# The first image and its embedding weights in three transfers instead of two, the last of them asked for behind the first's landing

## Chip, cores, metric

The kernel runs on the 8 cores of one Trainium2 chip. The batch is split: each core computes 4 of the 32 images, with all weights for itself, and no core talks to another. The metric is the device time of the slowest core, in microseconds (us). Images are counted from 0 on each core, as in the code: image 0 is the first of a core's four.

## What is computed

Per image: 14 x 14 patches of 768 numbers are embedded into 192 columns, a class token and 128 rows of text are added (325 tokens), and one transformer block follows.

```
hidden = einsum('npd,hd->nph', patchify(x), W_lin) + b_lin
h = concatenate([cls, hidden, txt], axis=1)
h = h + attn(layernorm(h), qkv_w, c_proj_w)
h = h + ffn(layernorm(h), ...)
```

`attn` is causal attention with 12 heads of 16, RMS norm and rotation of q and k. `ffn` is a shared expert and the two best of three routed ones (inner size 384), weighted by a sigmoid router. All of it is in 4-byte floats.

## The kernel before

Every engine has its own program, written out by hand in the order of its instructions; semaphores join them. The four images go through a pipeline of three stages (embedding and QKV, attention, FFN), and the start of it, image 0 up to its QKV, has nothing else to run beside.

**Data of the start.** The host packs the embedding weights (192 columns) and image 0's patches (197 columns, the first one zero for the class token) side by side. The embedding sums over KT = 6 slabs of 128 rows. `first` holds on each partition two halves: three slabs of weights, then three slabs of the image, 597 kB (583.5 KB) per half. Both lie in the SBUF buffer `once`. Later, image 3 is loaded over image 0's places in that buffer (`own_x`, line 531).

**SyncE** (lines 503 to 532) asks for all loads, in this order: the two halves of `first` (lines 514, 515), the constants (516; biases, identity, mask, rotation), the four pieces of text 0 (512), the raw rows of the QKV and projection weights (519), image 1 (520), text 1, image 2 (522), text 2, four parts of the FFN weights (527, 529), then, once image 0 is embedded, image 3 (531) and text 3. Up to text 0 nothing is waited for; there it waits for a memset of VectorE. All of these transfers run on one queue, spread over 16 DMA engines.

**TensorE** begins with a few matmuls on a buffer of ones (`WARM_COLS`), then `embed_halves` (line 609): for each half, when it has landed, three slabs into the accumulator of tokens 0 to 127 and three into that of tokens 128 to 196. A matmul on plain 4-byte floats shows as two records, so each half is 12 records. Then follow four more matmuls on ones (`LOAD_STEPS`), the wait for image 1, `embed_tile` for image 1's first tile, the turning of image 0's normalised rows into columns (`norm1_turn`, line 574 in the profile), image 1's second tile, and image 0's QKV (`project_qkv`, 30 matmuls, ten for each of three tiles of tokens). All matmuls are put out by the helper in line 570.

**Image 0's chain.** When the last embedding matmul is done and text 0 and the constants are there, VectorE adds the biases (`first_sum`, line 1627) and takes the moments (1634 to 1639), GpSimd makes the inverse root (1436 to 1442), ScalarE scales the rows into `wide` (1168, 1159), and TensorE turns them. Before that ScalarE rounds the raw rows of weights to their high parts (`wa_hi`, `wb`, `wr`), as soon as these have landed, and VectorE takes the low parts behind the moments; QKV needs them.

Of the kernel before, what the change touches and what calls it, by code (L numbers as in the profile page):

```python
# [21 lines left out]
CORES, IMAGES = 8, 32  # L22
BATCH, CHANNELS, IMAGE = IMAGES // CORES, 3, 224
# [5 lines left out]
TXT, DIM = 128, 192  # L29
# [12 lines left out]
P = 128  # L42
H = 64
KT = PATCH_DIM // P
TILES = 3
SEEN = 1 + PATCHES
# [31 lines left out]
C_SIN = C_COS + TILES * HEAD_DIM // 2  # L78
C_ROUTER = C_SIN + TILES * HEAD_DIM
C_COLS = C_ROUTER + EXPERTS  # L80
HALF_KT = KT // 2
HALF_COLS = HALF_KT * (DIM + SEEN)

CHUNKS = INNER // P
UNITS = FFNS * CHUNKS
# [86 lines left out]
def build(nc, first, x_cols, txt, w_rows, w_ffn, w_down, constants, out):  # L172
    with ExitStack() as ctx:
        def sb(name, shape, dt=F32):
            return ctx.enter_context(nc.sbuf_tensor(name, shape, dt))
# [4 lines left out]
        def f32(view):  # L180
            return view.bitcast(F32)
# [9 lines left out]
        hidden = sb("hidden", [P, P], F32R)  # L191
        power = sb("power", [P, 3, TILES])
        once = sb("once", [P, KT * DIM + KT * SEEN])
        halves = once[:].rearrange("p (j c) -> p j c", c=HALF_COLS)
        own_x = halves[:, :, HALF_KT * DIM:]
        wa_hi = sb("wa_hi", [P, W_ROWS], F32R)
        wa_lo = sb("wa_lo", [P, W_ROWS], F32R)
        wb = sb("wb", [P, W_ROWS], F32R)
# [49 lines left out]
        s_x = [ctx.enter_context(nc.semaphore(f"image_{b}_loaded")) for b in range(BATCH)]  # L248
# [4 lines left out]
        s_main = ctx.enter_context(nc.semaphore("n1_main_applied"))  # L253
        s_ffn_high = ctx.enter_context(nc.semaphore("ffn_high"))
        s_v1 = ctx.enter_context(nc.semaphore("second_v_evicted"))
        s_half = [ctx.enter_context(nc.semaphore(f"embed_half_{j}_loaded")) for j in range(2)]
        s_rows = ctx.enter_context(nc.semaphore("raw_rows_loaded"))
        s_ffn = [ctx.enter_context(nc.semaphore(f"raw_ffn_{j}_loaded")) for j in range(SPLIT_PARTS)]
        s_down = ctx.enter_context(nc.semaphore("raw_down_loaded"))
# [204 lines left out]

        def w_tok_part(j):

            at = j % HALF_KT * DIM
            return halves[:, j // HALF_KT, at:at + DIM]


        def x_part(b, j, cols):

            if b in apart_x:
                return apart_x[b][:, j, cols]
            at = HALF_KT * DIM + j % HALF_KT * SEEN
            return halves[:, j // HALF_KT, at + cols.start:at + cols.stop]

        def q_doubled_at(m, b):

# [13 lines left out]
        def doublings():  # L493

            return ((0, 1, (1, 2)), (2, GROUPS, (PAIRS, PAIRS)))
# [4 lines left out]
        def turns(turn):  # L500

            for i in range(1, BATCH + 1):
                turn(i, i < BATCH, i + 1 < BATCH, i < BATCH, True)

        @block.sync
        def _(sp):

            def load_text(b):

                for at, to in zip(TEXT_AT, TEXT_AT[1:]):  # L510
                    into = h0[SEEN1 + at:SEEN1 + to, b, 1, :] if to <= TXT1 else h0[at - TXT1:to - TXT1, b, 2, :]
                    sp.dma_start(into, txt[b, at:to, :]).then_inc(s_txt[b], 16)

            sp.dma_start(halves[:, 0], first[:, 0]).then_inc(s_half[0], 16)
            sp.dma_start(halves[:, 1], first[:, 1]).then_inc(s_half[1], 16)
            sp.dma_start(const[:], constants).then_inc(s_const, 16)
            sp.wait_ge(s_clear, 1)
            load_text(0)
            sp.dma_start(raw_rows, w_rows).then_inc(s_rows, 16)
            sp.dma_start(apart_x[1], x_cols[0]).then_inc(s_x[1], 16)  # L520
            load_text(1)
            sp.dma_start(apart_x[2], x_cols[1]).then_inc(s_x[2], 16)
            load_text(2)
            for j in range(SPLIT_PARTS):
                at, to = SPLIT_AT[j], SPLIT_AT[j + 1]
                if to <= RAW_IN_HT:
                    sp.dma_start(raw_in_ht[:, at:to], w_ffn[:, at:to]).then_inc(s_ffn[j], 16)
                else:
                    sp.dma_start(raw_apart[:, at - RAW_IN_HT:to - RAW_IN_HT], w_ffn[:, at:to]).then_inc(s_ffn[j], 16)
            sp.wait_ge(s_first_embedded, 1)  # L530
            sp.dma_start(own_x, x_cols[2].rearrange("p (j k) c -> p j (k c)", j=2)).then_inc(s_x[3], 16)
            load_text(3)


            def double_k(m, pairs, b):

                kept, done = m % 2, k_doubled[m].sem
                sp.dma_start(f32(kt[1 - kept:P:4, pairs, :]), f32(kt[kept + 2:P:4, pairs, :])).then_inc(done, 16)
                sp.dma_start(f32(kt[3 - kept:P:4, pairs, :]), f32(kt[kept:P:4, pairs, :])).then_inc(done, 16)


            def start_double_k(b):

                for first, groups, ends in doublings():
                    sp.wait_ge(kt_kept.sem, kt_kept.at(b, groups))
                    for m, end in zip((first, first + 1), ends):
                        double_k(m, slice(m, end, 2), b)


            def turn(i, D, L, A, F):  # L550
                b1, b2, b3 = i + 1, i, i - 1
                if A and i > 1:
                    start_double_k(b2)
                if F:
                    sp.wait_ge(summed.sem, summed.at(b3, SUMS - 1))
                    sp.dma_start(out[b3, 0:2 * P, :].rearrange("(t p) d -> p t d", p=P), o[:, 0:2, :]).then_inc(stored.sem, 16)
                    sp.wait_ge(summed.sem, summed.at(b3, SUMS))
                    sp.dma_start(out[b3, 2 * P:TOKENS, :], o[0:REAL2, 2, :]).then_inc(stored.sem, 16)

            start_double_k(0)  # L560
            start_double_k(1)
            sp.dma_start(w_down_s[:], w_down).then_inc(s_down, 16)
            turns(turn)
            sp.wait_ge(stored.sem, stored.at(BATCH - 1, 32))

        @block.tensor
        def _(pe):

            def mm(dst, lhs, rhs, first, last):
                return nc.tensor.matmul(dst, lhs, rhs, start=first, stop=last)  # L570
# [29 lines left out]
            def embed_tile(b, bank, t):  # L600

                n = (P, SEEN1)[t]
                for j in range(KT):
                    last = mm(ps[0:n, bank, t * DIM:(t + 1) * DIM], x_part(b, j, slice(t * P, t * P + n)),
                              w_tok_part(j), j == 0, j == KT - 1)
                return last


            def embed_halves():

                for j, loaded in enumerate(s_half):
                    pe.wait_ge(loaded, 16)
                    for t, n in enumerate((P, SEEN1)):
                        for i in range(j * HALF_KT, (j + 1) * HALF_KT):
                            last = mm(ps[0:n, EMBED_BANK + t, 0:DIM], x_part(0, i, slice(t * P, t * P + n)),
                                      w_tok_part(i), i == 0, i == KT - 1)
                last.then_inc(s_first_embedded, 1)
# [438 lines left out]
            def embed_last(part):  # L1056

                t, n = part // 4, (P, SEEN1)[part // 4]
                for j in range(part % 4 * KT // 4, (part % 4 + 1) * KT // 4):
                    last = mm(ps[0:n, START_EMBED_BANK[3], t * DIM:(t + 1) * DIM], x_part(3, j, slice(t * P, t * P + n)),  # L1060
                              w_tok_part(j), j == 0, j == KT - 1)
                if part == 7:
                    last.then_inc(s_first_embedded, 1)
# [19 lines left out]
            for n in WARM_COLS:  # L1083
                mm(ps[:, WARM_BANK[0], 0:n], ones[:, 0:P], ones[:, 0:n], True, True)
            pe.wait_ge(s_clear, 2)
            embed_halves()
            for n in range(LOAD_STEPS):
                mm(ps[:, WARM_BANK[0], 0:512], ones[:, 0:P], ones[:, 0:512], True, True)
            pe.wait_ge(s_clear, 3)
# [988 lines left out]
```

## Time and profile before

| what | us |
|---|---|
| timed runs before: median (lowest to highest of 3) | 241.19 (241.03 to 241.46) |
| the profiled execution's own time | 239.64 |
| its span on the slowest core (core 3) | 237.7 |
| span of the cores | 235.0 to 237.7 |
| TensorE matmul busy, core 3 | 225.9 (95%) |
| VectorE / ScalarE / GpSimd busy, core 3 | 163.3 / 129.3 / 95.7 |

The profile is of one execution; times in it are microseconds from the span's start on the core named. A busy TensorE is not one at its peak, as its records overlap. PE is TensorE's matmuls, DVE is VectorE, ACT is ScalarE, POOL is GpSimd, SP is SyncE; SPq are the issues of DMAs on SyncE. A DMA's landing is when its semaphore is complete. KB are 1024 bytes, kB and GB/s count in thousands.

### The profile page before, as it was taken

To read this page: it belongs to the slowest core of one execution; us is meant where nothing else is said; L and a number is where in the kernel's file an instruction comes from. 1 tells how busy PE (TensorE), PEld (TensorE's weight loads), DVE (VectorE), ACT (ScalarE), POOL (GpSimd) and SP (SyncE) were. 2 spreads that over 40 slices of the span, in tenths; PEclk is the share of its full clock that TensorE was granted. 3 is DMA by queue.
4 is the path that set the end of the run, shared out by engine and by line. 5 is a ranking of instruction groups with operands and counts; after the bars stand their busy time and mean duration, and the time that the engine had idled before them with its cause. 6 is when DMAs were issued, how large, how long until landed. Compare 5 with 4: busy or idle time off the path is not lost.

```text
span 237.7 us, 4669 instructions; the slowest of 8 cores (235.0 to 237.7 us)
## 1 busy us (share of the span) xinstructions
PE 225.9 (95%) x1769; PEld 201.2 (85%) x1769; DVE 163.3 (69%) x451; ACT 129.3 (54%) x268; POOL 95.7 (40%) x144
## 2 busy tenths in 40 slices
PE   4899999989999999999999999999999999999994
PEld 1768979869797887999978879999888698999994
DVE  6047999958659864799855548798555467456694
ACT  2044869766838874553857844456666412266500
POOL 7020206013947740263395511643655202039920
PEclk9999999999999999999999999999999999999999
DMA  6999705001450000000340000002400000100001
GB/s 139 296 304 307 254 1 141 32 3 39 129 204 0 0 3 1 3 0 0 92 121 0 4 0 4 0 0 79 134 0 3 3 0 0 46 0 0 0 4 42
DMA packets 7030, 14.19 MB, mean 60 GB/s; under 512 B 1484, under 2 KB 4832, under 8 KB 6880
## 3 DMA queue, kind: packets, MB, share of 16 engines
q1 hardware_dynamic: 5984, 11.89, 16.0%
q0 software_dynamic: 1024, 2.00, 3.5%
q8 instruction: 14, 0.23, 0.4%
q14 instruction: 8, 0.07, 0.1%
HBM read 8.89 MB, written 1.00 MB: 42 GB/s over the span
## 4 chain that ended last, share of the span: by engine, by line
PE 78%; DVE 7%; ACT 6%; DMA 4%; issue 2%; POOL 2%; DVEq 0%; ACTq 0%; POOLq 0%
PE ps L570 73%; PE ps L574 4%; DMA once<-in_first 2%; DMA qt_up<-qt_up 1%; ACT probs L1188 1%; ACT wide L1168 1%; DVE qk_split L1714 1%; PE ps L894 1%; ACT qt_up L1159 1%; ACT qt L1159 1%; DVE stats L1634 1%; POOL rstd L1438 1%; DVE rotated L1708 1%; ACT once L1176 1%; ACT wf L1159 1%
## 5 line engine op out<-in xcount | busy, mean ns | idle before, releaser
L570 PE MATMUL ps<-xt,wf 128*128 128x326 f32 (+1 forms) x480 | 81.6, 326 | 1.1 <-ACT qt_up L1159 0.6
L570 PEld LDWEIGHTS ps<-xt,wf 128*128 128x128 f32 (+1 forms) x480 | 68.8, 188 | 7.7 <-issue 4.1
L1566 DVE SCALAR_TENSOR_TENSOR once<-once,ps 128x326 f32<-128x326 f32 x48 | 23.6, 492 | 30.8 <-ACT once L1176 30.7
L570 PE MATMUL ps<-w_down_s,ht 128*128 128x192 f32 (+1 forms) x228 | 39.9, 328 | 0.0
L1188 ACT ACTIVATE probs<-ps 128x792 f32<-128x792 f32 (+1 forms) x48 | 31.4, 668 | 15.1 <-PE ps L570 14.7
L570 PEld LDWEIGHTS ps<-w_down_s,ht 128*128 128x128 f32 (+1 forms) x228 | 35.0, 175 | 1.4
L1176 ACT ACTIVATE once<-ps 128x326 f32<-128x326 f32 x48 | 21.2, 442 | 21.1 <-PE ps L570 20.9
L1573 DVE TENSOR_TENSOR ht<-once,ps 128x326 f32<-128x326 f32 x48 | 23.8, 495 | 1.6
L1430 POOL TENSOR_TENSOR probs<-probs,const 128x512 f32<-128x512 f32 x17 | 20.2, 1190 | 11.2 <-ACT probs L1188 11.1
L1168 ACT ACTIVATE wide<-h,rstd 128x192 f32<-128x192 f32 (+1 forms) x30 | 14.4, 519 | 10.6 <-POOL rstd L1442 10.5
L489 POOL DMA_DIRECT2D qt<-qt x16 | 8.9, 557 | 26.9 <-ACT qt_up L1159 25.7
L570 PE MATMUL ps<-qt,kt 128*128 128x198 f32 (+4 forms) x72 | 16.9, 272 | 1.2 <-ACT probs L1188 0.7
L570 PE MATMUL ps<-qt_up,kt 128*128 128x198 f32 (+5 forms) x73 | 16.6, 264 | 0.0
L1436 POOL TENSOR_TENSOR rstd<-mean_var,power 128x3 f32<-128x3 f32 x8 | 1.6, 198 | 35.2 <-DVE mean_var L1639 35.1
L570 PE MATMUL ps<-probs,v_ones 128*32 128x326 f32 (+2 forms) x288 | 14.0, 334 | 0.0
L570 PE MATMUL ps<-wa_hi,xt 128*128 128x288 f32 (+1 forms) x48 | 13.9, 305 | 0.1
L570 PEld LDWEIGHTS ps<-qt,kt 128*128 128x128 f32 (+3 forms) x72 | 11.6, 171 | 2.2 <-ACT probs L1188 1.4
L1159 ACT ACTIVATE rotated<-ps 128x384 f32<-128x384 f32 (+1 forms) x16 | 7.6, 474 | 9.9 <-PE ps L570 9.9
L570 PEld LDWEIGHTS ps<-probs,v_ones 128*32 128x32 f32 (+1 forms) x288 | 8.0, 109 | 5.8 <-issue 1.1
L570 PE MATMUL ps<-once 128*128 128x192 f32 (+1 forms) x48 | 11.0, 384 | 1.8 <-DMA once<-in_first 1.8
L570 PEld LDWEIGHTS ps<-qt_up,kt 128*128 128x128 f32 (+3 forms) x73 | 11.8, 171 | 0.0
L570 PEld LDWEIGHTS ps<-once 128*128 128x128 f32 (+1 forms) x48 | 8.7, 199 | 3.3 <-issue 2.5
(182 smaller groups left out, 436.5 us busy)
## 6 DMA issues: line engine op xcount, KB each, us to landing
ht<-in_w_ffn SPq DMA_DIRECT2D x2, 768.0 KB, 10.1
raw_apart<-in_w_ffn SPq DMA_DIRECT2D x2, 768.0 KB, 14.1
kt<-kt SPq DMA_DIRECT2D x16, 81.5 KB, 2.7
probs<-in_x_cols SPq DMA_DIRECT2D x2, 591.0 KB, 9.6
once<-in_first SPq DMA_DIRECT2D x2, 583.5 KB, 6.8
w_down_s<-in_w_down SPq DMA_DIRECT2D x1, 1152.0 KB, 7.5
probs<-in_w_rows SPq DMA_DIRECT2D x1, 772.0 KB, 8.1
out<-o SPq DMA_DIRECT2D x4, 192.0 KB
```

Source lines behind the costliest of these rows:

```text
L489: queue.dma_start(f32(q[row + 1 - kept:row + H:2, pairs, :]), f32(q[row + kept:row + H:2, pairs, :])).then_inc(done, 16)
L570: return nc.tensor.matmul(dst, lhs, rhs, start=first, stop=last)
L574: return nc.tensor.transpose(dst, src, ident[0:n, 0:n])
L894: return nc.tensor.transpose(ps[:, bank, tile_cols(t)].bitcast(F32R), x, ident_r[0:c, 0:c])
L1159: return nc.scalar.activation(dst, src, ACT.Copy)
L1168: return nc.scalar.activation(dst, src, ACT.Identity, bias=coef[:, 3, t:t + 1], scale=coef[:, 0, t:t + 1])
L1176: nc.scalar.activation(tanh_g[:, k % 2, :], ps[:, unit_banks(k, b)[0], 0:COLS], ACT.Tanh, scale=0.5).then_inc(tanh_done.sem, 1)
L1188: nc.scalar.activation(dst, src, ACT.Exp, scale=ATTN_SCALE / ROOT_GAIN ** 2).then_inc(exp_done.sem, 1)
L1430: nc.gpsimd.tensor_tensor(d, d, shaped(causal[:], [[0, 2], [0, 2], [1, P]]), ALU.mult).then_inc(masked.sem, 1)
L1438: nc.gpsimd.tensor_tensor(coef[:, 0, :], coef[:, 1, :], power[:, 1, :], ALU.pow).then_inc(root.sem, 1)
L1566: v.scalar_tensor_tensor(out=gated[:, k % 2, :], in0=tanh_g[:, k % 2, :], scalar=1.0, in1=ps[:, unit_banks(k, b)[0], 0:COLS], op0=ALU.add, ...
L1573: v.tensor_tensor(ht[:, k, :], gated[:, k % 2, :], ps[:, unit_banks(k, b)[1], 0:COLS], ALU.mult).then_inc(h_ready.sem, 1)
```

## The change

The six slabs are packed in three pieces of two slabs each (weights, then image; 389 KB or 398 kB per piece) instead of two of three. SyncE asks for pieces 0 and 1 at once, then waits until piece 0 has landed, and only then asks for piece 2 and for everything behind it. TensorE waits for each piece and runs its eight records; the matmuls as such, their number and their accumulators stay. Image 3's load into the same places is split in three runs per partition instead of two.

```diff
+PIECES = 3
+PIECE_KT = KT // PIECES
+PIECE_COLS = PIECE_KT * (DIM + SEEN)
...
-            sp.dma_start(halves[:, 0], first[:, 0]).then_inc(s_half[0], 16)
-            sp.dma_start(halves[:, 1], first[:, 1]).then_inc(s_half[1], 16)
+            for j, loaded in enumerate(s_piece):
+                if j == PIECES - 1:
+                    sp.wait_ge(s_piece[0], 16)
+                sp.dma_start(pieces[:, j], first[:, j]).then_inc(loaded, 16)
             sp.dma_start(const[:], constants).then_inc(s_const, 16)
             sp.wait_ge(s_clear, 1)
             load_text(0)
...
-            sp.dma_start(own_x, x_cols[2].rearrange("p (j k) c -> p j (k c)", j=2)).then_inc(s_x[3], 16)
+            sp.dma_start(own_x, x_cols[2].rearrange("p (j k) c -> p j (k c)", j=PIECES)).then_inc(s_x[3], 16)
...
-            def embed_halves():
-
-                for j, loaded in enumerate(s_half):
+            def embed_pieces():
+
+                for j, loaded in enumerate(s_piece):
                     pe.wait_ge(loaded, 16)
                     for t, n in enumerate((P, SEEN1)):
-                        for i in range(j * HALF_KT, (j + 1) * HALF_KT):
+                        for i in range(j * PIECE_KT, (j + 1) * PIECE_KT):
```

SyncE's program at its start, before. `once<-in_first` are the halves, `h<-in_txt` the texts, `probs<-in_w_rows` the raw rows of weights, `probs<-in_x_cols` image 1 (and, further on, image 2); what a row waits for is in brackets.

```order
L514 DMA once<-in_first 128x1167
L515 DMA once<-in_first 128x1167
L516 DMA const<-in_constants 128x715
L512 DMA h<-in_txt 48x192 [waits buffers_cleared]
...
L519 DMA probs<-in_w_rows 128x1544
L520 DMA probs<-in_x_cols 128x1182
```

The same place in the changed kernel:

```order
L518 DMA once<-in_first 128x778 x2
L518 DMA once<-in_first 128x778 [waits embed_piece_0_loaded]
L519 DMA const<-in_constants 128x715
L513 DMA h<-in_txt 48x192 [waits buffers_cleared]
...
L522 DMA probs<-in_w_rows 128x1544
L523 DMA probs<-in_x_cols 128x1182
```

The order of the loads is the same; a third transfer of the first data has come in, and with it the wait, which now stands ahead of the constants, the text, the rows and image 1.

TensorE at its start, before: the matmuls on ones, the embedding of image 0 (`once`), the matmuls on ones again, image 1.

```order
L570 MATMUL ps<-once 128x192 [waits embed_half_0_loaded,buffers_cleared]
L570 MATMUL ps<-once 128x192 x2
L570 MATMUL ps<-once 69x192 x3
L570 MATMUL ps<-once 128x192 [waits embed_half_1_loaded]
L570 MATMUL ps<-once 128x192 x2
L570 MATMUL ps<-once 69x192 x3
L570 MATMUL ps<-v_ones 128x512 x4
L570 MATMUL ps<-once,probs 128x192 [waits image_1_loaded,buffers_cleared]
```

And in the changed kernel:

```order
L573 MATMUL ps<-once 128x192 [waits embed_piece_0_loaded,buffers_cleared]
L573 MATMUL ps<-once 128x192
L573 MATMUL ps<-once 69x192 x2
L573 MATMUL ps<-once 128x192 [waits embed_piece_1_loaded]
L573 MATMUL ps<-once 128x192
L573 MATMUL ps<-once 69x192 x2
L573 MATMUL ps<-once 128x192 [waits embed_piece_2_loaded]
L573 MATMUL ps<-once 128x192
L573 MATMUL ps<-once 69x192 x2
L573 MATMUL ps<-v_ones 128x512 x4
L573 MATMUL ps<-once,probs 128x192 [waits image_1_loaded,buffers_cleared]
```

The twelve matmuls come in three groups with a wait ahead of each, instead of two; what follows them is the same.

## Rows read from the trace of the kernel before

**Rows 1.** The cores: span of each, and its mean granted TensorE clock.

```profile
core 0: 235.4 us, clock 1.000
...
core 3: 237.7 us, clock 1.000
```

**Rows 2.** Chain of waits on core 3: start us, us, what.

```profile
0.74 5.81 DMA once<-in_first
...
6.68 6.15 PE ps L570 x24
...
12.93 0.63 DVE h L1627 x2
...
16.74 1.43 ACT wide L1168 x3
...
18.70 0.76 PE ps L574 x6
19.46 5.94 PE ps L570 x42
```

**Rows 3.** Chain of waits on core 0, from 4.71 to 23.4 us.

```profile
4.71 9.84 DMA probs<-in_x_cols
...
14.69 2.19 PE ps L570 x12
...
17.45 5.95 PE ps L570 x42
```

**Rows 4.** Timeline of core 3: start us, us, instruction, count, idle before and releaser.

```profile
2.14 2.95 SPq L512 DMA_DIRECT2D h<-in_txt  x4
...
5.55 0.65 SPq L520 DMA_DIRECT2D probs<-in_x_cols  x1
...
6.68 6.13 PE L570 MATMUL ps<-once 128*128 128x192 f32 x24 [1.82 <-DMA once<-in_first]
...
13.25 0.84 ACT L1159 ACTIVATE wa_hi<-probs 128x768 fp32r<-128x768 f32 x1 [11.02 <-DMA probs<-in_w_rows]
```

**Rows 5.** DMA issues of core 3, half 0, half 1, image 1: KB, us to landing.

```profile
once<-in_first SPq DMA_DIRECT2D x1, 583.5 KB, 5.8
...
once<-in_first SPq DMA_DIRECT2D x1, 583.5 KB, 7.7
...
probs<-in_x_cols SPq DMA_DIRECT2D x1, 591.0 KB, 10.2
```

**Rows 6.** DMA issue of core 0's half 0.

```profile
once<-in_first SPq DMA_DIRECT2D x1, 583.5 KB, 4.0
```

**Rows 7.** Timeline of core 0, SyncE's text 0 and TensorE's half 0.

```profile
2.15 2.12 SPq L512 DMA_DIRECT2D h<-in_txt  x4
...
4.85 2.19 PE L570 MATMUL ps<-once 128*128 128x192 f32 x12
```

**Rows 8.** Windows of core 3, matmuls on `once`: busy us, count, granted clock, DMA.

```profile
6.70:10.30 3.60, 3.60 (x11) 1.00 0.98 314
10.90:12.60 1.70, 1.70 (x12) 1.00 0.94 274
```

**Rows 9.** Windows of core 3: TensorE, clock, share of the DMA engines, GB/s.

```profile
0.70:1.80 1.10, 0.00 (x0) 1.00 0.00 0
...
1.80:6.55 4.75, 2.93 (x4) 1.00 0.93 201
1.80:15.70 13.90, 11.94 (x36) 1.00 0.96 269
9.10:13.60 4.50, 4.50 (x21) 1.00 1.00 308
```

**Rows 10.** Window of core 0 up to the landing of half 0.

```profile
1.80:4.72 2.92, 2.78 (x4) 1.00 0.96 283
```

**Rows 11.** Page, DMA issues: the doubling of k's rows, a small transfer.

```profile
kt<-kt SPq DMA_DIRECT2D x16, 81.5 KB, 2.7
```

**Rows 12.** Instructions on `ht`: ScalarE's first reading of the FFN weights.

```profile
L1159 ACT ACTIVATE wf<-ht x1: 1470/1470/1470, 28.1 to 28.1; 128x1536 fp32r<-128x1536 f32 x1
```

More of the change, by code:

```diff
@@ L80 @@
 C_COLS = C_ROUTER + EXPERTS
-HALF_KT = KT // 2
-HALF_COLS = HALF_KT * (DIM + SEEN)
+PIECES = 3
+PIECE_KT = KT // PIECES
+PIECE_COLS = PIECE_KT * (DIM + SEEN)
 CHUNKS = INNER // P
@@ L193, in build @@
         once = sb("once", [P, KT * DIM + KT * SEEN])
-        halves = once[:].rearrange("p (j c) -> p j c", c=HALF_COLS)
-        own_x = halves[:, :, HALF_KT * DIM:]
+        pieces = once[:].rearrange("p (j c) -> p j c", c=PIECE_COLS)
+        own_x = pieces[:, :, PIECE_KT * DIM:]
         wa_hi = sb("wa_hi", [P, W_ROWS], F32R)
@@ L255, in build @@
         s_v1 = ctx.enter_context(nc.semaphore("second_v_evicted"))
-        s_half = [ctx.enter_context(nc.semaphore(f"embed_half_{j}_loaded")) for j in range(2)]
+        s_piece = [ctx.enter_context(nc.semaphore(f"embed_piece_{j}_loaded")) for j in range(PIECES)]
         s_rows = ctx.enter_context(nc.semaphore("raw_rows_loaded"))
@@ L465, in w_tok_part @@
         def w_tok_part(j):
-            at = j % HALF_KT * DIM
-            return halves[:, j // HALF_KT, at:at + DIM]
+            at = j % PIECE_KT * DIM
+            return pieces[:, j // PIECE_KT, at:at + DIM]
         def x_part(b, j, cols):
@@ L474, in x_part @@
                 return apart_x[b][:, j, cols]
-            at = HALF_KT * DIM + j % HALF_KT * SEEN
-            return halves[:, j // HALF_KT, at + cols.start:at + cols.stop]
+            at = PIECE_KT * DIM + j % PIECE_KT * SEEN
+            return pieces[:, j // PIECE_KT, at + cols.start:at + cols.stop]
         def q_doubled_at(m, b):
@@ L1085, in _ @@
             pe.wait_ge(s_clear, 2)
-            embed_halves()
+            embed_pieces()
             for n in range(LOAD_STEPS):
@@ L2062 @@
                                 rot_sin.reshape(P, -1), b_router], axis=1)
-    w_tok, x_cols = w_tok.reshape(P, 2, HALF_KT * DIM), x_cols.reshape(CORES, BATCH, P, KT, SEEN)
-    firsts = [np.concatenate([w_tok, x_cols[c, 0].reshape(P, 2, HALF_KT * SEEN)], axis=2) for c in range(CORES)]
+    w_tok, x_cols = w_tok.reshape(P, PIECES, PIECE_KT * DIM), x_cols.reshape(CORES, BATCH, P, KT, SEEN)
+    firsts = [np.concatenate([w_tok, x_cols[c, 0].reshape(P, PIECES, PIECE_KT * SEEN)], axis=2) for c in range(CORES)]
     shared = {"w_rows": w_rows, "w_ffn": w_ffn, "w_down": w_down, "constants": constants}
```

## Prediction

> **What bounds the kernel now.** I began with the cores, because the time is that of the slowest one: core 3, the slowest, ends at 237.7 us, core 0 at 235.4 [rows 1]; the others lie near or between these two. The profiled execution took 239.64 us beside its span of 237.7, so 1.9 us lie around the span; the median of the timed runs, 241.19, is 1.55 above it. The sum below is made against the profiled execution and carried to the median as a difference.
>
> Next I read the chain of waits. On core 3, the slowest, it is: first half of the embedding data, landing at 6.55; TensorE over both halves to 12.83; the sums, moments and roots of image 0 to 18.56; then TensorE without a break to 25.40 (0.76 turning image 0, 5.94 on the rest of image 1 and QKV) [rows 2]. On core 0 it is another: image 1 lands at 14.55, and TensorE runs from 14.69 to 23.40 without waiting, 2.19 us on image 1's first tile, then on the turning, the second tile and QKV [rows 3]. After that point both need the same: 237.7 − 25.40 = 212.3 us and 235.4 − 23.40 = 212.0. So **the end of the span is the end of image 0's QKV plus 212**, and that end is set by whichever comes last of two things:
> - image 1 landed, + 0.14, + 8.70 (core 0's 14.69 to 23.40);
> - image 0's chain, from its last embedding matmul.
>
> On core 3 image 1 landed at 5.55 + 10.2 = 15.75 us [rows 4, 5]; that alone would give 15.75 + 0.14 + 8.70 = 24.6. It ended at 25.40, because image 0's chain was late.
>
> Why late: TensorE idles 1.82 us behind its warm-up matmuls, which end at 4.86, and then 24 embedding matmuls take 6.13 us [rows 4]. On core 0 the first half lands 4.0 us behind its issue, at 4.7 [rows 6], and its twelve matmuls start at 4.85 and take 2.19 us [rows 7]. The granted-clock column reads 1.00 in both stretches of core 3, but it holds 11 matmuls in 3.60 us and then 12 in 1.70 us [rows 8]; I take the spacing, and read the level of 1.2 GHz up to about 10.5 and 2.4 GHz behind it. So core 3's embedding is bound by TensorE: its second half landed at 1.21 + 7.7 = 8.9 [rows 5].
>
> **The change part by part.**
>
> *First third.* It is 398 kB in place of 597. No byte moved before 1.80 us, 1.1 after the first issue [rows 9]; the half then took 5.8 − 1.1 = 4.7 us on core 3. Two thirds of that is 3.1: the third lands at 5.0. Bounds: 4.6 (398 kB at the 201 GB/s of the first microseconds [rows 9] end at 3.8, plus 0.8: core 0's half, 597 kB at its 283 GB/s [rows 10], ends at 3.9 and landed at 4.7), and 6.55 (no gain: in the 4.75 us before the half landed 955 kB were moved, so the engines work on transfers behind it too [rows 9]). I take 5.0: TensorE starts at 5.1 instead of 6.68, with a gap of 0.3 in place of 1.82.
>
> *Wait of SyncE.* Behind it stand the last third, the constants, four text transfers, the rows of weights, image 1, and the rest. From 5.05, with issue times as they are (half a microsecond each for the first two, 2.12 to 2.95 for four texts [rows 4, 7]), the rows are issued at 8.1 to 9.0, with first bytes 1.1 later, at 9.2 to 10.1, and image 1 half a microsecond behind, at 8.6 to 9.5 instead of 5.55. What the DMA engines themselves lose: the second third (398 kB) is queued before the wait, and the last third's bytes can come at 6.2, so about 0.5 us is lost there; the thirds, constants and texts together are as many bytes as before.
>
> *Image 1.* Rows and image 1 are 1396 kB; at 308 GB/s [rows 9] that is 4.5 us, ending at 13.7 to 14.6 on average; the landing lags the average by 0.8 (core 0's first half) to 1.7 us (core 3's: 597 kB at 201 GB/s end at 4.8, it landed at 6.55). Bounds 14.5 and 16.3, around today's 15.75. I take 15.75, no shift: before 15.70 core 3 moved 13.90 x 269 = 3739 kB [rows 9], though what is queued up to image 1 is only 3055, so 684 kB went to later transfers early; a later issue takes from those first.
>
> *Embedding.* The last third is as far behind in bytes as the second half was, so it lands at about 8.9 (bounds 8.2 and 9.9 by the same rates and lags). Eight matmuls follow: 1.4 us at the spacing of 2.4 GHz, 2.6 at 1.2 GHz. End 10.3 to 11.5, in place of 12.83. The texts are issued by 8.1 to 8.95 and small transfers of this trace need some 2.7 us from issue to landing [rows 11], so they are there at 10.8 to 11.7. Image 0's chain takes 18.70 − 12.93 = 5.77 us from there [rows 2]: 16.6 to 17.5.
>
> *TensorE.* Image 1's first tile ends at 15.75 + 0.14 + 2.19 = 18.1, behind that chain, so core 3 becomes what core 0 is. QKV ends at 24.6 instead of 25.40. **Sum: −0.8 us**. The slowest core then ends at 236.9, the execution at 238.8, and the median at **240.4**.
>
> *Costs at nothing.* The rows land at 12.6 to 14.4 by the same working; ScalarE rounds them in two operations of 0.84 [rows 4] and then needs 18.56 − 16.74 = 1.8 for the normalised image 0 [rows 2]: 17.9 at the worst, still before 18.1. If that cover went, each further microsecond would count. Image 2 (605 kB, 2.0 us at 308 GB/s) then lands near 18 and the first 786 kB of FFN weights near 21; TensorE takes up image 2 behind QKV, at 24.6, and ScalarE reads those weights at 28.1 [rows 12]. Image 3 now goes into three pieces per partition instead of two; it is wanted only behind image 0's scores. TensorE's matmuls are as many as before, in three groups of eight instead of two of twelve; GpSimd's queue is not touched. On fast cores the chain is already image 1's, so nothing is gained.
>
> By a rule of the Trainium skill this is the wrong direction: DMA: Bandwidth & Descriptors, Rules for kernel authors, says to issue a DMA early and wait on it late, and asks for 1 MiB or more per transfer. Its fit for one DMA (Anatomy of one DMA, about 2.0 us plus bytes over 436 GB/s, taken there on GpSimd's path) gives an estimated 2.9 us for a third asked alone, so 8.0 for the last one, and 3.4 for the first half, which needed 5.8 here. By the rule the sum would hold only the 3 us of later asking, and the end would be that of rival C.
>
> **The rivals.**
>
> *A. More is gained.* The timed runs are 1.55 us longer than the profiled one. If that is a slowest core whose embedding stays at 1.2 GHz longer still, image 0's chain is later there, image 1 is not, and the new kernel takes that off too: with two thirds of the difference, 0.8 + 1.0 = 1.8, 239.4. For: core 3 differs from core 0 by just this, and the level depends on what TensorE did before. Against: nothing shows the clock of the timed runs. Chance 0.17.
>
> *B. No change.* Image 1 lands 0.5 to 0.9 later on the slow cores (its upper bound, 16.3, is 0.55 later), and the new bound falls nearly where the old was: 241.1. For: SyncE's row of issues is 3 to 4 us late, and image 1 is now the only bound. The change also does nothing if the first third lands no earlier than the half did. Chance 0.24.
>
> *C. Slower.* The first third lands at 6.5 on a slow core, since the engines work on both thirds at once. The rows' first bytes then come at 10.8 to 11.6, image 1 ends on average at 15.3 to 16.1 and lands at 16.1 to 17.8; with 17.2, QKV ends at 26.0, +0.65: 241.85. It decides from an image 1 that lands later than 16.56. Against: two thirds of the bytes, with a third queued behind rather than 950 kB. Chance 0.14.
>
> **How the numbers follow.** The forecast (image 1 shifts by −0.4 to +0.35, gain 0.45 to 1.2) has 0.45. About 0.2%, 0.48 us, is what a measurement of this kernel can tell from no change: faster is the forecast nearly whole, with A: 0.60; B and the forecast's edge: 0.26; C: 0.14. The range takes in A and B whole and a little of C: 239.3 to 241.7; the forecast's own is 240.0 to 240.75.
>
> **What would show it.** Right: on core 3 and its like the first third lands near 5.0, the embedding ends before 11.6, TensorE then idles until image 1 has landed (no wait for ScalarE's normalised image ahead of the turning), image 1 lands at 15.75 within 0.4, and 212 us follow. Wrong: image 1 lands past 16.5, DMA engines idle between 8 and 10 us, or ScalarE's rounding of the rows ends last.

## The result, and the profile after

The changed kernel is slower: 242.75 us median (241.90 to 244.66, 7 runs) beside 241.19 (239.77 to 242.01, 7 runs) for the kernel before, a ratio of 1.0083 with a 95% interval of 1.0053 to 1.0113. The profiled execution took 243.26 us with a span of 241.5, against 239.64 and 237.7. Executions that were some per cent longer, with one or more cores at a low clock for much of the time, are left out of the ratios and of the medians in the table below, so that those of e4_fill8 rest on four of its 14 runs, those of e8_fill6 on eight of 12, those of e9_six on 11 of 12 and those of the other experiments on all of theirs.

The cores (span and mean granted clock; rows 1 are those of before):

```profile
core 0: 238.4 us, clock 0.999
...
core 3: 237.2 us, clock 0.998
core 4: 241.5 us, clock 0.986
core 5: 236.9 us, clock 0.998
```

Core 3, the slowest before, gained 0.5 us; the forecast gave it 0.8. Now another core ends last, 3.8 us later than core 3 did before, and its mean clock is the lowest. Its chain of waits (start us, us, what), to be laid beside [rows 2, 3]:

```profile
5.47 0.36 SPq L513
...
7.49 0.36 SPq L522
7.85 0.04 issue
7.89 9.87 DMA probs<-in_x_cols
17.76 0.14 issue
17.89 4.18 PE ps L573 x12
22.07 1.09 PE ps L577 x6
23.16 6.17 PE ps L573 x42
```

The chain is now SyncE's queue of issues, then image 1, then TensorE. Two things are new. Image 1 lands at 17.76; before, this core's matmuls on it began at 15.23, so it landed at 15.10, and that is 2.66 us. And what TensorE does from there to the end of QKV takes 29.33 − 17.89 = 11.44 us instead of the 8.70 of [rows 3], another 2.74. Both together are 5.4 us, and the core's span went from 235.9 to 241.5. What follows QKV took 212.0 to 212.8 us on all eight cores, as the prediction has it.

Why image 1 is late begins in SyncE's timeline on core 4 (start us, us, instruction, count):

```profile
0.74 4.15 SPq L518 DMA_DIRECT2D once<-in_first  x3
4.93 0.43 SPq L519 DMA_DIRECT2D const<-in_constants  x1
5.41 2.04 SPq L513 DMA_DIRECT2D h<-in_txt  x4
7.49 0.36 SPq L522 DMA_DIRECT2D probs<-in_w_rows  x1
7.89 0.43 SPq L523 DMA_DIRECT2D probs<-in_x_cols  x1
```

The three thirds take until 4.89, since the third one waits for the first. Then come the constants and four small texts, and the rows of weights, 4.93 before, are asked for at 7.49, image 1 at 7.89 instead of 5.34. What the DMA engines did meanwhile shows between 9.5 and 12 us (stretch, its length, TensorE's busy time and records, granted clock, share of the DMA engines, GB/s). Before, core 4:

```profile
9.50:12.00 2.50, 2.50 (x14) 1.00 0.96 321
```

After, core 4 and core 5, which is the other of its pair:

```profile
core 4: us, PE busy (x), PEclk, DMA share, GB/s
9.50:12.00 2.50, 2.50 (x12) 1.00 0.90 125
...
core 5: us, PE busy (x), PEclk, DMA share, GB/s
9.50:12.00 2.50, 2.50 (x10) 1.00 0.98 282
```

Core 4 moved 125 GB/s in place of 321, with its engines shown busy 0.90 of the time: 0.49 MB less in 2.5 us, which at 321 GB/s is an estimated 1.5 us. Earlier, from 5.4 to 6.5, it was 88 GB/s in place of 229, another 0.16 MB or 0.5 us. From 1.8 to 12 us as a whole it moved 189 GB/s in place of 262, 0.74 MB less. Every pair shows the same: cores 0, 2, 4 and 6 moved 106, 188, 125 and 139 GB/s from 9.5 to 12, cores 1, 3, 5 and 7 moved 309, 323, 282 and 294. Image 1 landed at 17.44, 17.28, 17.76 and 17.50 on cores 0, 2, 4 and 6, and at 15.31, 15.92, 15.25 and 16.13 on their neighbours 1, 3, 5 and 7.

What it does to TensorE, on core 4 (the bracket is the idle time before and its releaser):

```profile
9.09 1.57 PE L573 MATMUL ps<-once 128*128 128x192 f32 x8 [0.70 <-DMA once<-in_first]
10.49 3.60 PE L573 MATMUL ps<-v_ones 128*128 128x512 f32 x8
17.89 4.18 PE L573 MATMUL ps<-once,probs 128*128 128x192 f32 x12 [3.80 <-DMA probs<-in_x_cols]
21.87 1.29 PE L577 MATMUL ps<-const,wide 128*128 128x128 f32 x6
```

Image 0's embedding is done at 10.66 and the matmuls on ones at 14.09; behind them lie 3.80 us with nothing to do. The windows of the same core (columns as above) show the granted clock falling in them:

```profile
14.00:16.00 2.00, 0.09 (x1) 1.00 0.99 320
16.00:16.50 0.50, 0.00 (x0) 1.00 1.06 248
16.50:17.00 0.50, 0.00 (x0) 0.69 1.08 316
17.00:18.00 1.00, 0.11 (x1) 0.50 0.91 276
18.00:20.00 2.00, 2.00 (x7) 0.50 0.97 326
...
24.00:26.00 2.00, 2.00 (x16) 1.00 1.04 280
```

From 17 to about 23 us TensorE runs at 0.50, the level of 1.2 GHz: the twelve matmuls take 4.18 us instead of the 2.19 of [rows 3], the turning 1.09 instead of 0.57. Idle time alone doesn't set it: core 0 idled 3.48 us in the same execution, kept 1.00 and paid nothing, core 1 idled 2.54 and its twelve took 3.39. But in each of the seven runs the slowest core is one with a mean clock of 0.986 to 0.993.

### The profile page after: what moved, and what is told of

Same layout as the page of the kernel before. It is cut to its first block, busy times and chain, and to the rows that moved or that the text cites. A ratio compares the mean times of both kernels' runs of the same rounds, so it can differ in the third digit from the quotient of the medians.

```text
span 241.5 us, 4670 instructions; the slowest of 8 cores (236.9 to 241.5 us)
## 1 busy us (share of the span) xinstructions
PE 227.7 (94%) x1769; PEld 202.8 (84%) x1769; DVE 163.3 (68%) x451; ACT 129.3 (54%) x268; POOL 95.7 (40%) x144
## 4 chain that ended last, share of the span: by engine, by line
PE 76%; DVE 7%; DMA 5%; ACT 5%; issue 3%; SPq 1%; POOL 1%; ACTq 0%
PE ps L573 71%; PE ps L577 5%; DMA probs<-in_x_cols 4%; ACT probs L1191 1%; DMA qt_up<-qt_up 1%; DVE qk_split L1717 1%; ACT qt_up L1162 1%; PE ps L897 1%; ACT qt L1162 1%; SPq L513 1%; ACT wide L1171 1%; DVE rotated L1711 1%; ACT once L1179 1%; DVE ps L1953 1%; ACT wf L1162 1%
## 5 line engine op out<-in xcount | busy, mean ns | idle before, releaser
L1191 ACT ACTIVATE probs<-ps 128x792 f32<-128x792 f32 (+1 forms) x48 | 31.4, 667 | 15.1 <-PE ps L573 14.6
L1433 POOL TENSOR_TENSOR probs<-probs,const 128x512 f32<-128x512 f32 x17 | 20.2, 1191 | 11.1 <-ACT probs L1191 10.9
L1171 ACT ACTIVATE wide<-h,rstd 128x192 f32<-128x192 f32 (+1 forms) x30 | 14.4, 519 | 8.8 <-POOL rstd L1445 8.7
L573 PE MATMUL ps<-once,probs 128*128 128x192 f32 (+1 forms) x48 | 10.6, 385 | 3.8 <-DMA probs<-in_x_cols 3.8
L573 PEld LDWEIGHTS ps<-once,probs 128*128 128x128 f32 (+1 forms) x48 | 9.2, 206 | 5.2 <-issue 4.6
L1162 ACT ACTIVATE rotated<-ps 128x384 f32<-128x384 f32 (+1 forms) x16 | 7.6, 474 | 10.1 <-PE ps L573 10.1
L1162 ACT ACTIVATE xt<-ps 128x326 fp32r<-128x326 f32 x16 | 6.3, 437 | 11.4 <-PE ps L577 11.3
## 6 DMA issues: line engine op xcount, KB each, us to landing
ht<-in_w_ffn SPq DMA_DIRECT2D x2, 768.0 KB, 10.3
```

The lines of the kernel that those rows point to most:

```text
L1162: return nc.scalar.activation(dst, src, ACT.Copy)
L1171: return nc.scalar.activation(dst, src, ACT.Identity, bias=coef[:, 3, t:t + 1], scale=coef[:, 0, t:t + 1])
L1191: nc.scalar.activation(dst, src, ACT.Exp, scale=ATTN_SCALE / ROOT_GAIN ** 2).then_inc(exp_done.sem, 1)
L1433: nc.gpsimd.tensor_tensor(d, d, shaped(causal[:], [[0, 2], [0, 2], [1, P]]), ALU.mult).then_inc(masked.sem, 1)
```

## The experiments

All start from the changed kernel; each was run in five rounds beside the kernel before. Letters in the expectations: L is the theory that the loss is the later asking, with the DMA engines short of work behind the wait; S that it is the split into smaller transfers; L2 that the small transfers issued between the wait and the rows make up much of L; C that TensorE's clock, lost while it waits for image 1, is a part of the price.

| run | what it is | median us | ratio to before (95%) |
|---|---|---|---|
| e1_no_wait | three pieces, no wait | 238.77 | 0.9936 (0.9911 to 0.9960) |
| e2_third_late | only piece 2 late, asked by ScalarE | 245.34 | 1.0204 (1.0169 to 1.0239) |
| e3_rest_late | three pieces at once, wait behind them | 241.77 | 1.0052 (1.0026 to 1.0077) |
| e5_text_first | text 0 asked ahead of the wait | 240.00 | 0.9974 (0.9950 to 0.9998) |
| e6_rows_wait | no wait until ahead of the rows | 243.25 | 1.0118 (1.0083 to 1.0153) |
| e7_act_at_once | piece 2 asked by ScalarE, no wait | 241.74 | 1.0044 (1.0022 to 1.0066) |
| e4_fill8 | as changed, 8 instead of 4 matmuls on ones | 241.27 | 1.0039 (0.9994 to 1.0084) |
| e8_fill6 | as changed, 6 instead of 4 | 240.33 | 1.0003 (0.9972 to 1.0034) |
| e9_six | six pieces, no wait | 240.61 | 1.0015 (0.9997 to 1.0032) |

### The split without the wait

```diff
             for j, loaded in enumerate(s_piece):
-                if j == PIECES - 1:
-                    sp.wait_ge(s_piece[0], 16)
                 sp.dma_start(pieces[:, j], first[:, j]).then_inc(loaded, 16)
```

> Three thirds as in the changed kernel, but SyncE doesn't wait. Theory L (the late asking: the DMA engines run dry behind the second third and again ahead of the rows of weights, so image 1 lands late): image 1 lands at 14.0 to 15.9 us on every core as in the kernel before, no stretch of 80 to 130 GB/s between 5 and 12 us, no granted clock under 0.99, and 240.2 to 241.2 us. Theory S (three smaller transfers in rows of 3112 bytes are what costs): image 1 stays at 15.3 to 17.8 us and the time at 242.3 or more.

238.77 us, ratio 0.9936: faster than both kernels. S falls: the same three pieces gain when nothing waits between them. Core 4's chain of waits in it:

```profile
4.79 0.57 SPq L520
5.36 0.04 issue
5.40 10.15 DMA probs<-in_x_cols
15.55 0.14 issue
15.69 2.19 PE ps L571 x12
17.88 0.56 PE ps L575 x6
18.45 5.94 PE ps L571 x42
```

Image 1 is asked for at 5.40 and landed at 15.55, on the other cores between 14.65 and 15.39, and the rate holds where it fell in the changed kernel; core 4's window from 9.5 to 12, as above:

```profile
9.50:12.00 2.50, 2.50 (x10) 1.00 0.94 298
```

Image 0's embedding ends at 10.2 to 10.9 on all eight cores, so that none is left with the late chain of [rows 2]. The spans are 235.3 to 236.9. So the split is worth −0.64% (1.5 us), and the wait costs the difference to 1.0083: 1.47%, some 3.5 us (the two intervals together are ±0.4%).

### Only the last piece late

SyncE asks for pieces 0 and 1 and goes on without a wait; ScalarE waits for piece 0 and asks for piece 2.

```diff
-                if j == PIECES - 1:
-                    sp.wait_ge(s_piece[0], 16)
-                sp.dma_start(pieces[:, j], first[:, j]).then_inc(loaded, 16)
+                if j < PIECES - 1:
+                    sp.dma_start(pieces[:, j], first[:, j]).then_inc(loaded, 16)
...
+            act.wait_ge(s_piece[0], 16)
+            act.dma_start(pieces[:, PIECES - 1], first[:, PIECES - 1]).then_inc(s_piece[PIECES - 1], 16)
```

> ScalarE, which has nothing else to do there, waits for the first third and asks for the last one; SyncE goes on to constants, text, rows and image 1 without waiting. So the last third is late and nothing else. Theory L: what costs is the lateness of all that stands behind, so image 1 lands by 16.2 us on every core, the embedding still ends by 11, and the time is 240 to 241.3 us. Rival (the lateness of the last third itself, or its being a third transfer, costs): 242.3 us or more with an embedding that ends at 12 or later.

The expectation of L missed: 245.34, ratio 1.0204. Image 1 came at 14.2 to 15.4, as L said, but the last piece itself was late. On core 4 it is asked for at 4.60, and needs 10.1 us, where the two ahead of it need 4.6 (DMA issues: KB each, median us to landing):

```profile
once<-in_first SPq DMA_DIRECT2D x2, 389.0 KB, 4.6
...
once<-in_first ACTq DMA_DIRECT2D x1, 389.0 KB, 10.1
```

By then SyncE has asked for the constants, the text and the rows, and image 1 follows at 4.69. TensorE stands still ahead of its last eight embedding records:

```profile
14.72 2.93 PE L572 MATMUL ps<-once 128*128 128x192 f32 x8 [6.16 <-DMA once<-in_first]
```

On the eight cores the piece took 5.5 to 10.5 us. A second issuing engine did not let it overtake. So the rival that was written down holds on the six cores with the late piece, where the embedding ends at 15.0 to 18.1, and this run can't show what the lateness of the rest alone costs.

### The last piece from ScalarE, without a wait

The edit of e2_third_late without its `wait_ge`: ScalarE asks for piece 2 as its first DMA, at 0.73 us.

> ScalarE asks for the last third at its very start, without waiting; SyncE goes on as in the run with the last third alone late. If that run's late third (it landed 5.5 to 10.5 us behind its issue) came of being asked for when the engines already had some 2 MB queued, the third now lands by 9, the embedding ends by 11 on all cores and the time is 238.3 to 240.5 us. If it came of ScalarE's queue as such: 244 us or more again.

Neither alternative as written: 241.74, 1.0044. Piece 2 took 5.1 to 7.1 us, no longer 10, so as far as these two runs tell, the lateness of asking in e2_third_late, not the engine that asks, made most of it. But now the pieces of SyncE are slower, on core 4:

```profile
once<-in_first SPq DMA_DIRECT2D x2, 389.0 KB, 7.8
...
once<-in_first ACTq DMA_DIRECT2D x1, 389.0 KB, 6.9
```

The first piece, which lands at 4.18 to 4.65 in the changed kernel, came at 6.0 to 8.0, and the embedding ended at 12.5 to 14.7. The three now share the DMA engines from the start and land close together. The Trainium skill says the same (DMA: Bandwidth & Descriptors, Issuing engines are not separate DMA queues): transfers of several issuing engines run on the same 16 DMA engines and interleave there. This run agrees, with 7.8 us for a piece.

### The wait behind all three pieces

```diff
-                if j == PIECES - 1:
-                    sp.wait_ge(s_piece[0], 16)
                 sp.dma_start(pieces[:, j], first[:, j]).then_inc(loaded, 16)
+            sp.wait_ge(s_piece[0], 16)
             sp.dma_start(const[:], constants).then_inc(s_const, 16)
```

> All three thirds are asked for at once; SyncE waits for the first third ahead of the constants and all behind them. The engines then have 1195 kB queued and can't run dry behind the second third, but the rows of weights are still asked for at about 7 us. Theory L with both dry stretches of weight: the first is gone, the second is left, image 1 lands 0.7 to 1.5 us later than in the kernel before, 241.5 to 242.3 us. If only the first dry stretch counts: 240.5 to 241.2. If the lateness of the rest alone makes the loss whatever the engines have to do: 242.5 or more.

241.77, 1.0052, as expected. The rows are asked for at 6.6 to 7.2, image 1 lands at 15.25 to 17.1, and on cores 1, 3, 5 and 7 its first twelve matmuls take 2.95 to 4.18 us. So the loss doesn't need a late piece 2; it is what stands behind it.

### The small transfers ahead of the wait

```diff
                 if j == PIECES - 1:
+                    sp.wait_ge(s_clear, 1)
+                    load_text(0)
                     sp.wait_ge(s_piece[0], 16)
...
             sp.dma_start(const[:], constants).then_inc(s_const, 16)
-            sp.wait_ge(s_clear, 1)
-            load_text(0)
```

> The changed kernel, but text 0 (four small transfers, some 2 us of SyncE's time) is asked for ahead of the wait; behind the wait come the last third, the constants, the rows and image 1 as before. Theory L2 (what makes image 1 late is above all that SyncE, after the wait, needs 2 us for the texts, so that the rows come to engines that have run dry): the rows are asked for at 5.4 to 6.0 us instead of 7.3 to 7.6, the dry stretch of 9.5 to 12 us is gone, image 1 lands at 14.8 to 16.0, 239.5 to 241.0 us. Rival (the first dry stretch, behind the second third, is the loss): image 1 at 16.5 or later and 242 or more.

240.00, 0.9974, inside what L2 expected. The wait is still there, but SyncE uses it to issue the four texts; the rows are then asked for at 4.93 to 5.52, and image 1 lands at 14.1 to 16.7. Most of the loss is gone. What matters is when the large transfers behind the wait are asked for, and 2 us of that were the issues of four small ones.

### The wait ahead of the rows alone

```diff
-                if j == PIECES - 1:
-                    sp.wait_ge(s_piece[0], 16)
...
             load_text(0)
+            sp.wait_ge(s_piece[PIECES - 1], 16)
```

(ahead of the rows of weights.)

> Three thirds without the wait, but SyncE waits ahead of the rows of weights until the last third has landed (near 9 us). The engines run dry once, behind the text, and all 16 begin the rows together. If a restart costs no more than the time from asking to the first bytes: rows' bytes from about 10.1, image 1 lands at 15.4 to 16.5, 239.8 to 240.8 us. If the first packets of a restart are slow besides (over 0.5 us each, as at the program's start, for 1 to 2 us): image 1 at 16.5 to 18, the clock falls on some cores ahead of it, 241.3 to 243.5 us.

243.25, 1.0118: the second alternative. All of the first data, the constants and the texts are asked for at once, then SyncE waits for the last piece, and the DMA engines run dry. Core 3 (columns as above, with TensorE, its weight loads, VectorE, ScalarE, GpSimd):

```profile
8.00:9.00 1.00, 0.42 (x3) 0.28 (x3) 0.00 (x0) 0.00 (x0) 0.00 (x0) 1.00 0.51 184
9.00:10.00 1.00, 1.00 (x8) 0.91 (x8) 0.39 (x3) 0.00 (x0) 0.00 (x0) 1.00 0.05 14
10.00:11.00 1.00, 1.00 (x5) 0.52 (x4) 0.66 (x3) 0.00 (x0) 0.00 (x0) 1.00 0.17 37
11.00:12.00 1.00, 1.00 (x4) 0.52 (x3) 0.93 (x5) 0.00 (x0) 0.00 (x0) 1.00 0.83 266
```

The rows are asked for at 8.70 and only behind 11 us does the rate come back: over two microseconds from asking to work. On cores 1 and 2, which asked at 8.4, it was back between 10 and 11 (303 and 266 GB/s), on core 0, which asked at 8.97, only between 11 and 13. Image 1 landed at 18.01 here and at 15.10 on core 2; the pairs differ in this run too, by 1.3 to 2.9 us.

### TensorE kept busy

Theory C was tried with more matmuls on ones, nothing else changed.

```diff
-LOAD_STEPS, WARM_STEPS = 4, [7, 2, 3, 5, 2]
+LOAD_STEPS, WARM_STEPS = 8, [7, 2, 3, 5, 2]
```

> The changed kernel with eight matmuls on ones behind the embedding instead of four, some 3.4 us more, so that TensorE is kept at work until image 1 lands. Theory C (beside the late landing, the idle time ahead of image 1 takes the clock down to 1.2 GHz on some cores, and such a core is the slowest): the granted clock is 1.00 to 0.999 on all cores up to 60 us, image 1 lands as late as in the changed kernel, the slowest span falls from 241.5 to about 239, and the time to 241.0 to 241.8 us. If the clock has no part in it: 242.7 or more, as the fillers can only delay.

The ratio, 1.0039 (0.9994 to 1.0084), lies below that of the changed kernel, but the interval takes in nearly everything. In the profiled execution, 257.66 us, no core waits for image 1 any more, but the mean clock is 0.883 on cores 0 and 1 and 0.986 on core 2, where 0.999 or more was expected. The same with 6:

> The changed kernel with six matmuls on ones behind the embedding, half of what the run with eight added. Theory C: they end at 14.5 to 16, the idle time ahead of image 1 is 2.5 us at most, the granted clock stays at 1.00 between 14 and 24 us, and no core has a turning that takes over 0.6 us in its first image: 241.0 to 241.9 us, with image 1 as late as in the changed kernel. Rival (the clock costs nothing, all of the loss is image 1's): 242.5 us or more.

240.33, ratio 1.0003: somewhat better than C expected. In the profiled execution core 1 had image 1 as late as core 4 above:

```profile
10.75 5.31 PE L573 MATMUL ps<-v_ones 128*128 128x512 f32 x12
17.84 2.19 PE L573 MATMUL ps<-once,probs 128*128 128x192 f32 x12 [1.77 <-DMA probs<-in_x_cols]
19.87 0.73 PE L577 MATMUL ps<-const,wide 128*128 128x128 f32 x6
```

Its windows keep the clock at 1.00:

```profile
16.00:18.00 2.00, 0.23 (x2) 1.00 0.94 277
18.00:20.00 2.00, 2.00 (x14) 1.00 0.99 323
```

With 12 records on ones instead of 8 the idle time is 1.77 us, and the twelve take 2.19 again (2.12 to 2.19 on the eight cores). So of the 1.47% that the wait costs, the clock is about 0.80% (1.0083 to 1.0003, 1.9 us), and the later image 1 the rest, 0.67% (1.0003 to 0.9936, 1.6 us); by the intervals either share is uncertain by 0.4%.

This is the price at the start alone. Later in the same execution, which took 247.25 us, TensorE of core 6 waited 2.51 us for another transfer (`qt_up<-qt_up`, until 44.99), its granted clock was 0.50 from about 43.7 to 57.2, and the core ended at 245.4. Whether more matmuls on ones make such later losses more frequent wasn't tested.

### Six pieces, no wait

`PIECES = 6` in e1_no_wait.

> No wait, and six pieces of one slab each (199 kB) instead of three thirds: the size of the pieces alone is changed. The first piece lands near 3.5 us, before the warm-up matmuls are done at 4.7, so the embedding can't start earlier than with thirds; its end hangs on the last piece, behind the same 1195 kB, at 8.4 to 9.3, with four matmuls left instead of eight, 0.65 us less. SyncE issues three transfers more (some 1.4 us), so constants, text, rows and image 1 are asked for 1.4 us later, but with over 1 MB queued the engines don't run dry: image 1 at 14.6 to 15.7 as with thirds, and the time is that of thirds without the wait, ratio 0.990 to 0.996. If asking later costs even where the engines have work left: 0.998 or more.

240.61, ratio 1.0015: the gain that was expected is not there, and the second alternative holds. Six issues instead of three push the rows from 4.8 to 5.0 back to 6.1 to 6.8, and TensorE starts on image 1 at 15.56 on average over the cores instead of 15.10. That is under half a microsecond of the 1.9 between the two ratios; the rest fits the clock. Core 3:

```profile
9.72 3.60 PE L571 MATMUL ps<-v_ones 128*128 128x512 f32 x8
15.67 3.79 PE L571 MATMUL ps<-once,probs 128*128 128x192 f32 x12 [2.35 <-DMA probs<-in_x_cols]
```

and its windows:

```profile
15.00:16.00 1.00, 0.33 (x1) 0.76 0.98 313
16.00:17.00 1.00, 1.00 (x4) 0.50 1.03 309
```

`PIECES` also splits image 3's later load in six, but what follows QKV stays at 211.7 to 212.8 us on cores 0, 3, 5 and 7. Cores 3 and 5 pay for the clock in the profiled execution (3.79 and 3.31 us for the twelve). In all runs that its ratio rests on the slowest core has a mean clock of 0.990 to 0.993; in e1_no_wait it has 0.998 or more in ten of twelve. e1_no_wait is the best version found. It with five or six matmuls on ones wasn't tried.

## Why the prediction was wrong, step by step

The forecast of 240.4 had the wrong sign; 242.75 lies a microsecond above its range, on the side of rival C. Three terms failed, in a row: what the DMA engines lose behind the wait, image 1's landing, taken without a shift, and the work from there to the end of QKV, taken at TensorE's full clock.

*First third*: better than forecast. It landed at 4.18 to 4.65 (forecast 5.0, bounds 4.6 and 6.55), on most cores ahead of the lower bound.

*Embedding*: right in its mechanism, again somewhat early. It ended at 9.5 to 11.2 (forecast 10.3 to 11.5). On core 3 TensorE waits for image 1 ahead of its first tile, as forecast, and QKV ends at 18.81 + 5.94 = 24.75 (forecast 24.6, before 25.40).

*Wait of SyncE*: the rows were asked for even earlier than forecast, at 7.26 to 7.59 instead of 8.1 to 9.0, as the third came earlier and the texts took less; so later asking than foreseen isn't what failed. What failed is the line on the DMA engines, "so about 0.5 us is lost there". Core 4 alone shows 0.65 MB not moved in two stretches, an estimated 2 us. In e6_rows_wait engines that have run dry came back to the old rate some two to three microseconds after the next asking. That the low rate of the changed kernel from 9.5 to 12 is the same thing is argued, not shown, since its engines show as busy there.

*Image 1*: this is the step on which the sign hangs, "I take 15.75, no shift". Its reason was that a later issue takes first from the 684 kB moved early for other transfers. The landing fits it on cores 1, 3, 5 and 7 (15.25 to 16.13); on cores 0, 2, 4 and 6 it landed at 17.28 to 17.76, over both the upper bound of 16.3 and the 16.56 from which rival C decides. The sum was made for one core, and the time is that of the slowest of eight, so it falls on the worse of each pair. The rows of weights were late on the same four cores, landing at 15.1 to 15.4 where 14.4 was the worst foreseen, but no chain shows ScalarE's rounding: all eight wait for image 1.

*TensorE*: a term that the sum doesn't have. The prediction says that TensorE would idle until image 1 has landed, and takes 8.70 from there as the price of the rest. Behind 3.80 us of idle time core 4 needed 11.44. By e8_fill6 the term is about 0.80% (1.9 us), uncertain by 0.4%.

*Rivals.* What the forecast and A build on, slow cores whose late embedding goes, shows in e1_no_wait: without the wait 1.5 us are gained, between the forecast's 0.8 and A's 1.8. That such cores stay at 1.2 GHz longer in the timed runs than in the profile, which A assumes, isn't shown. C gave the right end, an image 1 past 16.56, by another way: C had the first third land at 6.5 on a slow core, but it came early everywhere, and image 1 was late all the same. C's price, +0.65 for an image 1 at 17.2, is also too low, as it too leaves TensorE at its full clock.

*The rule* of the Trainium skill that was set against the change (DMA: Bandwidth & Descriptors, Rules for kernel authors: issue early, wait late) pointed the right way. By that rule the runs agree: 0.9936 where nothing waits, 0.9974 where the wait is covered by issues, 1.0083 and 1.0118 where the large transfers are asked for late. The advice on size that the prediction sets beside it, 1 MiB or more per transfer, would have the split cost something. Here the measurement differs, and it decides: three pieces of 389 KB gained 0.64%, while six of 194.5 KB gained nothing.

So the change is two: the split, worth −0.64%, and the wait, +1.47%. The sum is +0.83%, and it is a sum by construction, as the wait's share is the difference.

Open: why the rate comes back slowly, why one core of a pair gets it 2 us before the other, and what decides which idle time costs TensorE its clock.

## What to carry to other kernels

A wait in a queue of issues delays everything behind it, so count what large transfers stand there and whether the bytes asked for ahead of it keep the DMA engines fed until the first of them, with the issues of small transfers between, is on its way. If they don't, add the time of coming back to the rate. Then ask what the engine that waits for the late load does meanwhile: for TensorE the price of idle time is not only the time. When a change has two parts, a split and a wait, time each alone: here one of them was the gain.

## What the runs showed that was not expected

- DMA engines shown busy 0.90 of a stretch moved 125 GB/s on core 4, where 0.96 had moved 321 in the kernel before. The share of busy time doesn't tell how much is moved.
- After a break the two cores of a pair come apart: in the changed kernel 309 and 106 GB/s on cores 1 and 0 in the same 2.5 us, and 1.4 to 2.5 us lie between the landings of image 1 in the four pairs. In the stretch ahead, 8 to 9.5 us, it was the other way round: 301 to 334 GB/s on cores 0, 2, 4 and 6, 175 to 195 on their neighbours. It is not the limit of a pair's sum: cores 4 and 5 moved 407 GB/s together then, and 648 in the same stretch before (321 and 327). The Trainium skill (HBM Reference, Specifications (TRN2)) has the two cores of a pair share one memory's bandwidth, with about 358 GB/s for each when both stream. The kernel before lies under that, and the 125 of core 4 lies so far under it that this share can't be what held it.
- TensorE's granted clock fell behind 2.35 us of idle time on one core (e9_six, core 3), and stayed behind 3.48 on another (the changed kernel, core 0).
